# Attention loop: the values' projection in the fifth unit, and VectorE's division ahead of a unit's scores

**Profile.** How to read it: one execution, slowest core, us unless ns; L and a number is a source line. 1 busy time by engine, 2 the same in 40 slices (tenths; PEclk the granted TensorE clock), 3 DMA queues, 4 the chain that set the end, 5 groups by cost and what they waited for, 6 DMA issues and landing times. The chain is left out here.

```text
span 1105.2 us, 25127 instructions
## 1 busy us (share of the span) xinstructions
PE 896.4 (81%) x8732; PEld 530.3 (48%) x8732; DVE 753.5 (68%) x1499; ACT 675.0 (61%) x1174; POOL 537.8 (49%) x616
## 2 busy tenths in 40 slices
PE   4676879999967889999999999999999997724930
PEld 3443434444423555565555556555555654513720
DVE  5898698888833656686677768667776776545526
ACT  5777856776633766766677667667766765501710
POOL 2452580000055555755665675566567654423750
PEclk9878899999988999999999999999999999865975
DMA  9963020000028001100110110011001000035669
GB/s 326 356 216 101 1 77 0 0 0 0 1 79 294 28 9 34 46 26 21 45 35 19 34 43 24 19 43 34 22 31 43 25 12 22 12 128 156 207 234 380
DMA packets 56496, 87.97 MB, mean 80 GB/s; under 512 B 7152, under 2 KB 29680, under 8 KB 55408
## 3 DMA queue, kind: packets, MB, share of 16 engines
q1 hardware_dynamic: 50288, 70.35, 18.7%
q0 software_dynamic: 3840, 12.59, 3.4%
q10 hardware_dynamic: 2304, 4.20, 1.0%
HBM read 59.06 MB, written 27.79 MB: 79 GB/s over the span
## 5 line engine op out<-in xcount | busy, mean ns | idle before, releaser
L1037 POOL TENSOR_TENSOR sm<-sm,mx 128x512 f32<-128x512 f32 x128 | 130.4, 1039 | 152.0 <-DVE mx L1236 152.0
L1111 ACT ACTIVATE pT<-bank 128x512 f32<-128x512 f32 x256 | 139.9, 605 | 63.2 <-PE bank L1383 32.0
L1231 DVE TENSOR_TENSOR sm<-bank,amask 128x512 f32<-128x512 f32 x128 | 82.2, 684 | 67.6 <-PE bank L1369 67.5
L1241 DVE TENSOR_REDUCE mxa<-bank 128x4 f32<-128x512 f32 x128 | 82.2, 684 | 37.8 <-PE bank L1369 37.2
L1105 ACT ACTIVATE sm<-sm 128x512 f32<-128x512 f32 x128 | 77.3, 631 | 20.0 <-POOL sm L1037 19.7
L649 POOL TENSOR_TENSOR rr<-sc,root 128x1 f32<-128x1 f32 x16 | 8.8, 551 | 161.8 <-DVE sc L751 161.8
L1412 PE MATMUL bank<-pT,vaug 128*32 128x128 f32 x2048 | 84.2, 283 | 0.0
L262 PE MATMUL bank<-attn_w,xTp 128*128 128x512 f16 x192 | 73.8, 384 | 12.0 <-ACT qkf L1122 7.5
L1426 PE MATMUL bank<-ident_h,stack 128*128 128x128 f16 x768 | 60.4, 223 | 27.3 <-DVE stT L1289 19.7
L1236 DVE TENSOR_REDUCE mx<-sm 128x4 f32<-128x512 f32 x128 | 81.1, 675 | 0.0
L1399 PE MATMUL bank<-ident_f,sm 128*128 128x128 f32 x512 | 73.9, 282 | 6.8 <-ACT sm L1105 6.5
(11 more groups left out here) (298 smaller groups left out, 2364.2 us busy)
## 6 DMA issues: line engine op xcount, KB each, us to landing
yrows<-oad SPq DMA_DIRECT2D x32, 256.0 KB, 3.1
attn_w<-yrows SPq DMA_DIRECT2D x16, 512.0 KB, 9.0
w_raw<-experts_dram SPq DMA_DIRECT2D x16, 288.0 KB, 3.0
wsplit<-w_two SPq DMA_DIRECT2D x16, 288.0 KB, 2.1
w_all<-wsplit SPq DMA_DIRECT2D x2, 2304.0 KB, 12.4
x<-x_dram SPq DMA_DIRECT2D x16, 256.0 KB, 8.6
ctxT<-ctxT_dram SPq DMA_DIRECT2D x16, 256.0 KB, 5.2
raw<-ffn_gate_dram SPq DMA_DIRECT2D x4, 1024.0 KB, 8.8
```

What stands on the lines that cost most here:

```text
L1037: nc.gpsimd.tensor_tensor(sm4[n % 4][:], sm4[n % 4][:], bc(mx4[n % 4][:].rearrange("p (h a) -> p h a", a=1), [P, 4, P]), ALU.subtract).the ...
L1111: nc.scalar.activation(pT[n % 4][:].rearrange("p h q -> p (h q)"), bank[BP[n % 2]][:], ACT.Copy if n < 8 else ACT.Exp).then_inc(t_out, 1)
L1231: nc.vector.tensor_tensor(sm4[n % 4][:], bank[BS[n % 2]][:].rearrange("p (h k) -> p h k", h=4), bc(amask[b.p][:].rearrange("p (a k) -> p a ...
L1241: nc.vector.tensor_reduce(mxa[:, e, 4 * u:4 * u + 4], bank[BS[e]][:].rearrange("p (h k) -> p h k", h=4), AX, ALU.max)\
```

**Timings so far.**

- time, median of 3 runs: 1111.4 us (1108.44 to 1116.68)
- time of the profiled execution: 1106.94 us
- its span: 1105.2 us
- PE busy in the span: 896.4 us (81%)
- VectorE busy: 753.5 us (68%)
- ScalarE busy: 675.0 us (61%)
- GpSimd busy: 537.8 us (49%)
- PE busy in 720 to 760 us: 37.49 of 40 us, granted clock 1.00
- VectorE busy in 720 to 760 us: 26.89 of 40 us

**Task.**

```python
q, k, v = (split_heads(ln(x) @ W) for W in (Wq, Wk, Wv))        # rotary q, k
w = softmax(q @ k.T * inv_sqrt_d + attention_mask)
attn_output = w @ v
a_k, a_v = split_heads(ctx @ Wk), split_heads(ctx @ Wv)
a_scores = tanh(gate) * softmax(q @ a_k.T * inv_sqrt_d)
x = x + (attn_output + a_scores @ a_v) @ Wo
```

**Modification.** On PE, the projection of the values moves from the fourth unit (u = 3) to the fifth; the turns of the query stack's two halves go from `general` to `general_late` of units 4 and 5, and that of the adapter keys' first half from `general_late` of unit 5 to that of unit 6, behind the adapter values' projection. At u = 0 the query projection goes ahead of the turn of the adapter keys' second half. ScalarE's and VectorE's copies out of the shared bank follow that order. On VectorE, in units 4 to 7, `norm` (the division of an output block of b2) goes ahead of `self_max` (the masked add and maxima of b1).

```diff
--- before.py
+++ after.py
@@ -1188,13 +1188,14 @@
                             high(b0, 2, bank[BGEN[1]][:].rearrange("p (h d) -> p h d", d=HD), ak_done, ta_done, ak_hi)
                         if u == 3 and b0:
                             high(b0, 0, rot[0][:], q_rot, tq_done, q_hi)
-                            copy_v(b0, 0, v_done, v_out)
                         if u == 3 and b1:
                             copy_stack(b1, 1, tk_done)
                         if u == 4 and b0:
-                            copy_stack(b0, 0, tq_done)
+                            copy_v(b0, 0, v_done, v_out)
                         if u == 5 and b0:
                             high(b0, 1, rot[1][:], k_rot, tk_done, k_hi)
+                        if u == 6 and b0:
+                            copy_v(b0, 1, av_done, av_out)
                         if u == 7 and following:
                             wait(act, v_done, following.at(1))
                             copy_xT(act, following, BGEN[1])
@@ -1206,10 +1207,10 @@
                             wait(act, wo_done, b3.at(1))
                             nc.scalar.activation(oTp[0][:].rearrange("p k t -> p (k t)"), bank[BGEN[0]][:], ACT.Copy)\
                                 .then_inc(otr_hi, 1)
-                        if u == 5 and b0:
+                        if u == 4 and b0:
+                            copy_stack(b0, 0, tq_done)
+                        if u == 6 and b0:
                             copy_stack(b0, 2, ta_done)
-                        if u == 6 and b0:
-                            copy_v(b0, 1, av_done, av_out)
                 run_steps(act, 5, step, large=True, begin=1)
 
             @block.vector
@@ -1295,10 +1296,12 @@
                     if b2:
                         ln.start(b2)
                     for u in range(NU):
+                        if u == 6 and b0:
+                            copy_stack(b0, 0, tq_done)
+                        if u >= 4 and b2:
+                            norm(b2, u - 4)
                         if b1:
                             adapter_max(b1, u) if u < 4 else self_max(b1, u - 4)
-                        if u >= 4 and b2:
-                            norm(b2, u - 4)
                         if u == 0 and b1:
                             copy_stack(b1, 2, ta_done)
                             low(b1, 1, rot[1][:], k_hi, tk_done, k_lo)
@@ -1451,6 +1452,9 @@
 
                     following, b0, b1, b2, b3, b4 = (at(k) for k in range(6))
                     g0, g1 = BGEN
+                    if u == 0 and b0 and (b0.i is not None or b0.off):
+                        pe.wait_ge(xT_out, b0.at(1, 1))
+                        project(g1, xTp, 0, q_done)
                     if u == 0 and b1:
 
                         if b3:
@@ -1458,9 +1462,6 @@
                         elif b2:
                             pe.wait_ge(st_act, b2.at(3, 3))
                         turn_half(b1, 2, 1, g0, ta_done)
-                    if u == 0 and b0 and (b0.i is not None or b0.off):
-                        pe.wait_ge(xT_out, b0.at(1, 1))
-                        project(g1, xTp, 0, q_done)
                     if u == 1 and b0:
                         pe.wait_ge(q_out, b0.at(1, 1))
                         project(g1, xTp, 1, k_done)
@@ -1474,10 +1475,6 @@
                         if b1:
                             pe.wait_ge(st_dve, b1.at(3, 3))
                         project(g0, oTp, 3, wo_done)
-                    if u == 3 and b0:
-                        pe.wait_ge(ak_hi, b0.at(1, 1))
-                        pe.wait_ge(ak_lo, b0.at(1, 1))
-                        project(g1, xTp, 2, v_done)
                     if u == 3 and b1:
                         pe.wait_ge(st_dve, b1.at(3, 3))
                         if b3:
@@ -1486,23 +1483,15 @@
                     if u == 3 and b4:
                         turn_rows(b4, b2)
                     if u == 4 and b0:
-                        if b0.i is None and b0.off == 0:
-                            pe.wait_ge(stack_set, 6)
-                            pe.wait_ge(vaug_set, 8)
-                            pe.wait_ge(gw_split, 1)
-                        pe.wait_ge(q_hi, b0.at(1, 1))
-                        pe.wait_ge(q_lo, b0.at(1, 1))
-                        pe.wait_ge(v_out, b0.at(1, 1))
-                        turn_half(b0, 0, 0, g1, tq_done)
+                        pe.wait_ge(ak_hi, b0.at(1, 1))
+                        pe.wait_ge(ak_lo, b0.at(1, 1))
+                        project(g1, xTp, 2, v_done)
                     if u == 4 and b2:
                         if b1:
                             pe.wait_ge(st_act, b1.at(3, 3))
                         elif b3:
                             pe.wait_ge(p3_x, b3.at(1, 1))
                         turn_back(b2, 0, g0)
-                    if u == 5 and b0:
-                        pe.wait_ge(st_act, b0.at(3, 1))
-                        turn_half(b0, 0, 1, g1, tq_done)
                     if u in (5, 6, 7) and b2:
                         pe.wait_ge(norm_done, b2.at(4, u - 4))
                         turn_back(b2, u - 4, g0)
@@ -1511,12 +1500,12 @@
                     if u == 5 and b1:
                         turn_max(b1, b2)
                     if u == 6 and b0:
-                        pe.wait_ge(st_act, b0.at(3, 2))
+                        pe.wait_ge(st_dve, b0.at(3, 1))
                         project(g1, ctxp[b0.p], 2, av_done)
                     if u == 7 and following:
                         pe.wait_ge(x_lo, following.at(1, 1))
                         if b0:
-                            pe.wait_ge(av_out, b0.at(1, 1))
+                            pe.wait_ge(st_act, b0.at(3, 2))
                         turn_x(pe, following, g1)
 
                 def general_late(at, u):
@@ -1540,8 +1529,20 @@
                             pe.wait_ge(otr_hi, b3.at(1, 1))
                             pe.wait_ge(otr_lo, b3.at(1, 1))
                         turn_half(b1, 1, 0, g0, tk_done)
+                    if u == 4 and b0:
+                        if b0.i is None and b0.off == 0:
+                            pe.wait_ge(stack_set, 6)
+                            pe.wait_ge(vaug_set, 8)
+                            pe.wait_ge(gw_split, 1)
+                        pe.wait_ge(q_hi, b0.at(1, 1))
+                        pe.wait_ge(q_lo, b0.at(1, 1))
+                        pe.wait_ge(v_out, b0.at(1, 1))
+                        turn_half(b0, 0, 0, g1, tq_done)
                     if u == 5 and b0:
-                        pe.wait_ge(st_dve, b0.at(3, 1))
+                        pe.wait_ge(st_act, b0.at(3, 1))
+                        turn_half(b0, 0, 1, g1, tq_done)
+                    if u == 6 and b0:
+                        pe.wait_ge(av_out, b0.at(1, 1))
                         turn_half(b0, 2, 0, g1, ta_done)
 
                 def step(at):
```

**Predicted.** PE was taken as the bound, busy about 37.5 of every 40 us; removing 21.6 us of stalls, nearly all turned into new waits (2.6 us a step against 2.2, 0.3 given back), gave 1109 us, range 1094 to 1121.

**Outcome.** Slower: a run takes 3.7% more time than it did.

The changed kernel takes 1153.91 us (median of four runs) against 1111.03 us before: the ratio is 1.0368, with a 95% interval of 1.0304 to 1.0432. The profiled execution took 1150.89 us, with a span of 1149.2 us against 1105.2.

The account below looks back on a forecast made before the run.

Parts of the forecast that it names:

- The waits the change removes: Attention loop, PE waiting for VectorE's query-stack copy (14.7 us over 11 steps) and division (6.9 us over 11): 2.0 us a step.
- The waits that take their place near the fifth unit: Fifth and sixth units: PE waits for adapter maxima (0.3 us), masked add (about 0.6) and probabilities (about 1.7): 2.6 us a step.
- The step that failed: Per-step sum: 2.6 us of new waits against 2.2 with the old wait on probabilities, 0.3 given back at the step's start.
- 0.3 us that it saw saved at the step's start: Step's start on PE: the query projection ahead of the adapter turn gives 0.3 us back.
- the 22 us: Attention loop: the two PE stalls on VectorE that the change aims at, 21.6 us in all, about 2% of the kernel.
- The strongest way to the other side: Attention loop: the delayed masked add costs 1 us a step more than counted, over 13 steps, giving 1124 us.

**Why the prediction was wrong.**

The main cause: VectorE's division ahead of a unit's own scores. That order alone, put into the kernel before, made it 5.2% slower (1168.44 us); PE's new deal alone (the values' projection in the fifth unit, the query projection first) made it 1.8% faster (1090.48 us); multiplied they give 3.3%, within the interval of the measured 3.7%.

**The waits the change removes: right.** The prediction counted PE's wait for VectorE's copy of the query stack and its wait for the division, 2.0 us a step, and said that the change takes both away. The trace after has neither. With the new deal and the old order both are gone as well, but for one wait of 1.4 us, so the division's place is not what removes them.

**The waits that take their place near the fifth unit: right, and well sized.** The prediction said that PE, at the fifth unit's scores sooner, would wait for the adapter maxima, and that VectorE, bound to divide first, would wait for PE's turn back of an output block behind the 2.6 us projection, so that the masked add starts late and PE waits for add and probabilities: 2.6 us a step in all, in place of 2.2 before. Measured in one step: 0.25 + 0.48 + 1.10 + 0.35 = 2.18 us. With the division first in the fifth unit alone the kernel took 1134.86 us, some 43 us over the kernel with the new deal and the old order; part of that is the clock, below.

**The step that failed: the sum ended there.** The prediction set 2.6 us of new waits, less 0.3 us that it saw saved at the step's start, against 2.2 of old ones, and concluded that "nearly all of the 22 us is turned into new waits": 1109 us. (The sum as it stands comes to 0.1 us a step more, not less; beside the miss that is nothing.) It left out two costs of the same order.

- The eighth unit. The same wait of VectorE for a turn back comes there too. It makes the masked add 1.3 us late, with it GpSimd's last subtraction and, behind that, the gating of the output, which PE needs at the start of the next step: 1.34 us of wait a step. The prediction worked out the fifth and sixth units and took the step's start for a gain of 0.3 us. With the division first in the eighth unit alone the kernel took 1106.47 us, about 14 us over the new deal with the old order.
- The clock. Behind the waits of 1.10 and 0.35 us PE runs at 1.2 GHz for a stretch in every step: 3.84 us for what takes 2.40. With five added matmuls in place of the first wait the granted clock stayed at 1.00 and the changed kernel took some 20 us less, 1130.88 us. The prediction has no term for the clock, though its price was in view: the kernel before, with waits of 0.53, 0.18 and 1.32 us in the same units, ran at the low clock in one step, near 714 us, and at full clock in the stretches of 40 us before and after. There the turn of the adapter keys took 1.00 us, elsewhere 0.62. The Trainium skill (TensorE: Matmul & The Clock Gate, "HAM oscillation — how this bites in real kernels") describes a matmul kernel in which the wait for a DMA throttles TensorE again in every pass of its loop, so that the next tile starts cold. The trace of the changed kernel shows the like once a step, behind waits for ScalarE, with 0.96 granted in each stretch of 40 us; it does not show it behind the 1.34 us wait for GpSimd.

The 2.18 us only take the place of the old 2.2, so these two are the loss: 1.34 + 1.44 = 2.8 us a step. The step grew by 2.5 (38.5 to 41.0), some 25 us over ten steps; the steps that fill and empty the pipeline lost some 20 us more, which makes the 44 us between the spans. What those 20 us consist of wasn't worked out.

**The strongest way to the other side** was named as a later masked add, 1 us a step more than counted, 1124 us. The waits that the late add leads to in the fifth and sixth units were no larger than counted (2.18 against 2.6 us); the price lay behind them, in the gated output and the clock.

**The change was judged as one.** Its two parts pull opposite ways. Moving PE's work alone removes both old waits, and the kernel gains 20 us. Dividing first is the wrong order with or without that move (5.2% slower in the kernel before, 5.6% in the kernel with the new deal), since PE's scores are there before its turn back is: 1.75 us before VectorE begins its add in the kernel before with that order, 3.8 us in the changed one.

What stays open: the new deal alone has a wait of its own, 9.6 us in 11 steps for VectorE's low half of the turned output. Whether the query projection ahead of the adapter turn causes it wasn't tried. And why the lower clock comes in every step of the changed kernel, but only in some steps of the kernel with the division first in the fifth unit alone, where PE's waits of 0.5, 1.1 and 0.3 us are the same, isn't known.

**What to carry to other kernels.**

On an engine that runs in order, put first the work whose input arrives first: moving a short operation (0.7 us) ahead of a long one costs not its own time but the wait for its input, and everything queued behind it. When such a chain is delayed, follow it in every unit where it occurs and to the last engine that hangs on it, across the step's border, before summing. And price idle time on a busy TensorE with what the clock takes afterwards: here 1.45 us of waits were followed, step after step, by a loss of 1.44 us more.

**What the runs showed of the hardware.**

That useless work can pay: five 128 x 512 matmuls (1.24 us on PE in each step) in an idle gap made the kernel some 20 us faster; the granted clock was then 1.00 instead of 0.96. And that the length of the waits alone does not tell whether the clock falls: waits of 0.53 or 0.61, then 0.18, then 1.3 us left it at full in the steps of the kernel before between 560 and 900 us, all but one; 0.48 or 0.57, 1.10 and 0.34 us lowered it in every step of the changed one, and the same three waits in only some steps of the kernel with the division first in the fifth unit alone.
